# Feature-interaction tower: the second transfer held for six gathers, and 36 units as three F32R products

**Trace summary.** The page is one execution under the profiler, slowest core; times in us unless marked ns, Lnnn a source line. Parts: engine busy times, 40 slices in busy tenths (PEclk is TensorE's granted clock), DMA queues, the critical chain, the costliest instruction groups (busy, mean ns, idle before and its releaser), DMA issues.

```text
span 212.3 us, 3081 instructions; the slowest of 8 cores (210.3 to 212.3 us)
## 1 busy us (share of the span) xinstructions
PE 190.1 (90%) x570; PEld 95.7 (45%) x570; DVE 162.2 (76%) x762; ACT 143.8 (68%) x953; POOL 38.7 (18%) x47
## 2 busy tenths in 40 slices
PE   0015999999899999999999999999999999999975
PEld 0004345445355444554454544544544545444554
DVE  0000797999767999979989979899799998899951
ACT  2001126896966788698887968859788789788810
POOL 5656232123213321232223000000000000000000
PEclk9999999999999999999999999999999999999988
DMA  7999999999999999999999999999999960000000
GB/s 158 290 321 306 320 376 311 333 332 330 336 333 337 336 327 338 326 323 322 323 326 343 333 340 309 315 346 312 336 343 326 346 211 3 0 2 0 2 3 0
DMA packets 7201, 56.13 MB, mean 264 GB/s; under 512 B 1776, under 2 KB 2289, under 8 KB 4110
## 3 DMA queue, kind: packets, MB, share of 16 engines
q1 hardware_dynamic: 5902, 53.31, 74.5%
q0 software_dynamic: 1280, 2.62, 5.2%
HBM read 55.93 MB, written 0.00 MB: 263 GB/s over the span
## 4 chain that ended last, share of the span: by engine, by line
PE 81%; DMA 6%; DVE 4%; ACT 4%; POOL 2%; issue 1%; DVEq 0%
PE psum L420 73%; DMA x<-tbl,idx 5%; ACT psum L305 4%; DVE psum L331 3%; PE psum L399 3%; PE psum L377 2%; POOL x L279 2%; PE psum L447 2%; DMA idx<-ids 1%; DVE psum L324 1%; PE psum L391 1%; PE psum L384 0%; PE psum L454 0%; ACT xT L291 0%; ACT hT L297 0%
## 5 line engine op out<-in xcount | busy, mean ns | idle before, releaser
L420 PE MATMUL psum<-k_raw,xT 128*128 128x512 f32 (+3 forms) x440 | 175.3, 551 | 0.0
L305 ACT ACTIVATE psum<-psum 128x128 f32<-128x128 f32 x460 | 120.4, 262 | 33.9 <-DVE psum L324 32.1
L420 PEld LDWEIGHTS psum<-k_raw,xT 128*128 128x128 f32 x440 | 79.1, 194 | 78.6 <-issue 71.1
L331 DVE SCALAR_TENSOR_TENSOR psum<-psum,x 128x128 f32<-128x128 f32 x320 | 82.9, 324 | 35.2 <-issue 21.2
L324 DVE TENSOR_TENSOR psum<-psum,x 128x512 f32<-128x512 f32 x115 | 81.6, 714 | 8.0 <-PE psum L420 6.4
L305 ACT ACTIVATION_READ_ACCUMULATOR psum<-psum 128x1 f32 x460 | 85.6, 186 | 0.0
L279 POOL DMA_INDIRECT x<-tbl,idx x40 | 37.9, 947 | 74.9 <-DMA k_raw<-kernels 67.4
L331 DVE DVE_READ_ACCUMULATOR psum<-psum,x 128x1 f32 x320 | 44.9, 140 | 0.0
L377 PE MATMUL psum<-ident,x 128*128 128x128 f32 x39 | 9.8, 307 | 18.4 <-DMA x<-tbl,idx 17.4
L291 ACT ACTIVATE xT<-psum 128x128 f32<-128x128 f32 (+2 forms) x25 | 8.1, 324 | 23.7 <-PE psum L377 22.1
L377 PEld LDWEIGHTS psum<-ident,x 128*128 128x128 f32 x39 | 5.6, 148 | 28.0 <-issue 22.3
(11 more groups left out here) (11 smaller groups left out, 3.4 us busy)
## 6 DMA issues: line engine op xcount, KB each, us to landing
k_raw<-kernels SPq DMA_DIRECT2D x24, 2048.0 KB, 14.3
w<-W SPq DMA_DIRECT2D x6, 256.0 KB, 13.5
k_raw<-kernels SPq DMA_DIRECT2D x3, 256.0 KB, 7.2
x<-tbl,idx POOLq DMA_INDIRECT x40, 8.4
w<-W SPq DMA_DIRECT2D x1, 512.0 KB, 12.2
w<-W SPq DMA_DIRECT2D x1, 56.0 KB
idx<-ids SPq DMA_DIRECT2D x1, 20.0 KB, 1.6
bias<-b SPq DMA_DIRECT2D x1, 2.0 KB
```

Source lines behind the costliest of these rows:

```text
L305: last = nc.scalar.activation(products, products, ACT.Copy, accum_out=h[:, DENSE + p:DENSE + p + 1])
L331: last = nc.vector.scalar_tensor_tensor(dots, dots, 1.0, x[:, i, :], ALU.mult, ALU.mult, accum_out=h[:, DENSE + p:DENSE + p + 1])
L420: last = nc.tensor.matmul(bank_cols(bank(u), n * EMBED, (n + pairs) * EMBED), xT[:, field_slot(j), :], k_raw[:, c % RAW, cols], start=True ...
```

**Timings so far.**

- time, median of 3 runs: 215.01 us (214.31 to 215.75)
- profiled execution, its time / slowest core's span: 214.52 / 212.3 us
- busy over the span: PE, DVE, ACT, POOL: 190.1, 162.2, 143.8, 38.7 us
- busy from 100 to 120 us: PE, DVE, ACT, POOL: 20.00, 18.44, 16.97, 4.71 us
- busy share of DMA, 10 to 160 us: 0.98 to 1.00
- DMA rate in slices 2 to 32 of 40: 290 to 376 GB/s

**Computes.**

```python
# e: [1024, 40, 128], one row gathered from each of 40 tables
row, col = all pairs i < j of 40 fields                    # 780 pairs
z = einsum('bnd,end,bne->bn', e[:, row], kernel, e[:, col])  # kernel [128, 780, 128]
h = concatenate([z, dense_ctx], axis=1)                    # [1024, 796]
h = maximum(h @ W_top1 + b_top1, 0)                        # [1024, 512]
h = maximum(h @ W_top2 + b_top2, 0)                        # [1024, 256]
y = h @ W_top3                                             # [1024, 1]
```

**Modification.** Transfers of the interaction kernels are now 4, 4, 8, 8, ... units, with three of one unit at the end; the second one waits until six fields are gathered. The first twelve gathers are issued without a wait, the others after later transfers. Every fourth unit from 31 to 171 (36 units) is computed from high and low parts: ScalarE writes the high part of the unit's columns and of the transposed fields as F32R, GpSimd subtracts to get the low parts, and TensorE adds high x high, high x low and low x high in PSUM. GpSimd issues gathers and subtractions in the order of the unit that needs them. ScalarE's share of the summing goes from 62 to 57 per cent.

```diff
-RAW = 7
+LOAD_SIZES = [4, 4] + [8] * ((UNITS - sum([4, 4]) - 3) // 8) + [1] * 3
+RAW = 56
 IN_FLIGHT = 2
+HELD, GATHERS_AHEAD = 1, 6
+SPLIT_RANGE = (31, 172, 4)
+SPLITS = 3
+SPLIT_LEAD = 5
+LOW_LEAD = 4
+GATHER_LEAD = 16
-GATHERS_FIRST = 6
-GATHER_EARLY = 6
+GATHERS_FIRST = 12
+GATHERS_AFTER = (0, 0, 3, 3, 3, 3, 2)
-ACT_SHARE = 62
+ACT_SHARE = 57
...
+            for l, (u, n) in enumerate(LOADS):
+                if u + n > RAW:
+                    sp.wait_ge(dots_ready, u + n - RAW)
+                if l >= IN_FLIGHT:
+                    sp.wait_ge(k_loaded[l - IN_FLIGHT], 16)
+                if l == HELD:
+                    sp.wait_ge(gathered[GATHERS_AHEAD - 1], 16)
+                sp.dma_start(raw_cols(u, 0, n * COLS),
+                             kernels[:, u * COLS:(u + n) * COLS]).then_inc(k_loaded[l], 16)
...
+            def low_of_fields(g):
+                f, fields = field_slot(GROUPS[g][0]), len(GROUPS[g])
+                pool.wait_ge(x_high_ready, x_splits_through(g))
+                nc.gpsimd.tensor_tensor(xT_low[:, f:f + fields, :].rearrange("p f b -> p (f b)"),
+                                        xT[:, f:f + fields, :].rearrange("p f b -> p (f b)"),
+                                        xT_high[:, f:f + fields, :].bitcast(F32).rearrange("p f b -> p (f b)"),
+                                        ALU.subtract).then_inc(x_low_ready, 1)
+
+            def low_of_unit(n):
+                pool.wait_ge(k_high_ready, n + 1)
+                nc.gpsimd.tensor_tensor(k_low[:, n % SPLITS, :], raw_cols(SPLIT_UNITS[n]),
+                                        k_high[:, n % SPLITS, :].bitcast(F32), ALU.subtract).then_inc(k_low_ready, 1)
+
+            work = sorted([(gathered_before(f), 0, f) for f in range(FIELDS)]
+                          + [(transposed_before(g) + 1, 1, g) for g in range(len(GROUPS)) if x_is_split(g)]
+                          + [(u - LOW_LEAD, 2, n) for n, u in enumerate(SPLIT_UNITS)])
...
+                    if x_is_split(n):
+                        nc.scalar.activation(xT_high[:, f:f + fields, :].rearrange("p f b -> p (f b)"), source,
+                                             ACT.Copy).then_inc(x_high_ready, 1)
...
+            def high_of_unit(n):
+                u = SPLIT_UNITS[n]
+                act.wait_ge(k_loaded[load_of(u)], 16)
+                if n >= SPLITS:
+                    act.wait_ge(dots_ready, SPLIT_UNITS[n - SPLITS] + 1)
+                nc.scalar.activation(k_high[:, n % SPLITS, :], raw_cols(u), ACT.Copy).then_inc(k_high_ready, 1)
...
                 if ACT_SUMS[u]:
...
+                    while rounded < len(SPLIT_UNITS) and SPLIT_UNITS[rounded] - SPLIT_LEAD <= u:
+                        high_of_unit(rounded)
+                        rounded += 1
                     sum_unit(u)
...
+                if u in SPLIT_UNITS:
+                    s = SPLIT_UNITS.index(u)
+                    pe.wait_ge(x_low_ready, x_splits_through(split_needs(u)))
+                    pe.wait_ge(k_low_ready, s + 1)
...
+                    if u in SPLIT_UNITS:
+                        high, low = k_high[:, s % SPLITS, start:stop], k_low[:, s % SPLITS, start:stop]
+                        nc.tensor.matmul(out, xT_high[:, field_slot(j), :], high, start=True, stop=False)
+                        nc.tensor.matmul(out, xT_high[:, field_slot(j), :], low, start=False, stop=False)
+                        last = nc.tensor.matmul(out, xT_low[:, field_slot(j), :], high, start=False, stop=True)
```

More of the change, by code:

```diff
@@ L21 @@
 F32 = mybir.dt.float32
+F32R = mybir.dt.float32r
 I32 = mybir.dt.int32
@@ L33 @@
 COLS = UNIT * EMBED
-CHUNK = 8
-CHUNK_COLS = CHUNK * COLS
 UNITS = PAIRS // UNIT
[L37 to L40, removed]
 BLOCKS = -(-IN1 // PART)
-RAW = 7
+LOAD_SIZES = [4, 4] + [8] * ((UNITS - sum([4, 4]) - 3) // 8) + [1] * 3
+RAW = 56
 IN_FLIGHT = 2
+HELD, GATHERS_AHEAD = 1, 6
 RING = 6
+SPLIT_RANGE = (31, 172, 4)
[3 more added lines that the diff above has]
+GATHER_LEAD = 16
 MISC_BANK, H1_BANK, Y_BANK = 6, 7, 0
@@ L50 @@
 FIELD_SLOTS = 12
-GATHERS_FIRST = 6
-GATHER_EARLY = 6
+GATHERS_FIRST = 12
+GATHERS_AFTER = (0, 0, 3, 3, 3, 3, 2)
 FIRST_FIELDS = 8
+SMALL_AT, W2_AT = 3, 20
 X_LEADS = {0: 1, 1: 3, 2: 4, 4: 6}
 Z_LAG = 10
-ACT_SHARE = 62
+BLOCK_LAG = 4
+ACT_SHARE = 57
 ACT_FROM = 7
@@ L103 @@
 ACT_SUMS = act_units()
+SPLIT_UNITS = list(range(*SPLIT_RANGE))
 def by_dve_through(u):
@@ L130, in field_slot, with load_of @@
     return f % FIELD_SLOTS
-def k_loaded_value(c):
-    return 16 * (c // RAW + 1)
+LOADS = [(sum(LOAD_SIZES[:l]), n) for l, n in enumerate(LOAD_SIZES)]
+def load_of(u):
+    return max(l for l, (first, _) in enumerate(LOADS) if first <= u)
 GROUPS = ([(1, 2)] + [(f,) for f in range(3, 20)] + [(f, f + 1) for f in range(20, 28, 2)]
@@ L148, in transposed_before, with gathered_before, fields_of, x_is_split @@
     return max(first_use(g) - lead, transposed_before(g - 1) if g else 0, 0)
+def gathered_before(f):
+    return 0 if f == 0 else transposed_before(min(g for g in range(len(GROUPS)) if f in GROUPS[g])) - GATHER_LEAD
+def fields_of(units):
+    return {j for u in units for _, j in unit_pairs(u)}
+def x_is_split(g):
+    return bool(fields_of(SPLIT_UNITS) & set(GROUPS[g]))
+def x_splits_through(g):
+    return sum(x_is_split(v) for v in range(g + 1))
+def split_needs(u):
+    return max(g for g in range(len(GROUPS)) if fields_of([u]) & set(GROUPS[g]))
 def block_pairs_end(q):
@@ L172, in gather_after @@
         return None
-    return 0 if n < GATHER_EARLY else 1 + (n - GATHER_EARLY) // 2
+    l = 0
+    while n >= GATHERS_AFTER[min(l, len(GATHERS_AFTER) - 1)]:
+        n -= GATHERS_AFTER[min(l, len(GATHERS_AFTER) - 1)]
+        l += 1
+    return l
 def tower(nc, dense_ctx, ids, tables, kernels, W1, b1, W2, b2, W3, y):
@@ L186, in tower @@
         xT = sb("xT", [PART, FIELD_SLOTS, PART])
-        k_raw = sb("k_raw", [PART, RAW, CHUNK_COLS])
+        xT_high = sb("xT_high", [PART, FIELD_SLOTS, PART], F32R)
+        xT_low = sb("xT_low", [PART, FIELD_SLOTS, PART], F32R)
+        k_raw = sb("k_raw", [PART, RAW * COLS])
+        k_high = sb("k_high", [PART, SPLITS, COLS], F32R)
+        k_low = sb("k_low", [PART, SPLITS, COLS], F32R)
         h = sb("h", [PART, IN1])
@@ L205, in tower @@
         dense_loaded = sem("dense_loaded")
-        k_loaded = [sem(f"k_loaded{s}") for s in range(RAW)]
-        k_last_loaded = [sem(f"k_last_loaded{n}") for n in range(LAST_UNITS)]
+        k_loaded = [sem(f"k_loaded{l}") for l in range(len(LOADS))]
         w1_loaded = [sem(f"w1_loaded{q}") for q in range(BLOCKS)]
@@ L213, in tower @@
         x_ready = sem("x_ready")
+        x_high_ready = sem("x_high_ready")
+        x_low_ready = sem("x_low_ready")
+        k_high_ready = sem("k_high_ready")
+        k_low_ready = sem("k_low_ready")
         block_ready = sem("block_ready")
@@ L229, in bank_cols, with raw_cols @@
             return psum[:, b * COLS + start:b * COLS + stop]
+        def raw_cols(u, start=0, stop=COLS):
+            return k_raw[:, (u % RAW) * COLS + start:(u % RAW) * COLS + stop]
         block = ctx.enter_context(nc.Block())
@@ L239, in _ @@
             sp.dma_start(idx[:, :], ids).then_inc(ids_loaded, 16)
[L240 to L254, removed]
+            for l, (u, n) in enumerate(LOADS):
[7 more added lines that the diff above has]
+                             kernels[:, u * COLS:(u + n) * COLS]).then_inc(k_loaded[l], 16)
+                if l == SMALL_AT:
                     sp.dma_start(bias1[:, :], b1).then_inc(bias_loaded, 16)
@@ L257, in _ @@
                     sp.dma_start(h[:, 0:DENSE], dense_ctx).then_inc(dense_loaded, 16)
-                if c % 3 == 2 and c // 3 < BLOCKS:
-                    load_w1(c // 3)
-                if c == LAST - 4:
+                if l >= SMALL_AT and (l - SMALL_AT) % 3 == 0 and (l - SMALL_AT) // 3 < BLOCKS:
+                    load_w1((l - SMALL_AT) // 3)
+                if l == W2_AT:
                     sp.dma_start(w2[:, :, :], W2.rearrange("(c p) n -> p c n", p=PART)).then_inc(w_loaded, 16)
@@ L274, in _, with gather @@
             pool.wait_ge(ids_loaded, 16)
-            for f in range(FIELDS):
+            def gather(f):
                 c = gather_after(f)
                 if c is not None and (f == GATHERS_FIRST or c > gather_after(f - 1)):
-                    pool.wait_ge(k_loaded[c % RAW], k_loaded_value(c))
+                    pool.wait_ge(k_loaded[c], 16)
                 nc.gpsimd.indirect_dma_start(
@@ L282, in _ @@
                 ).then_inc(gathered[f], 16)
+            def low_of_fields(g):
[12 more added lines that the diff above has]
+                          + [(u - LOW_LEAD, 2, n) for n, u in enumerate(SPLIT_UNITS)])
+            for _, kind, n in work:
+                if kind == 0:
+                    gather(n)
+                elif kind == 1:
+                    low_of_fields(n)
+                else:
+                    low_of_unit(n)
         @block.scalar
```

(31 more changed lines are left out.)

**After the run.** Change in run time: +8.9%.

The changed kernel takes 233.8 us against 215.0 us, 1.089 times the kernel before, with a 95% interval of 1.085 to 1.092. The profiled execution took 234.4 us and its slowest core's span is 232.6 us (212.3 before). Busy times over the span are PE 191.4, DVE 164.0, ACT 155.0 and POOL 92.8 us, so PE and DVE have hardly more work than before and stand idle for some 20 us longer. In all that follows, executions and cores with a slower clock on part of the chip are left out, which leaves a single execution of some kernels (marked so).

The account below looks back on a forecast made before the run. TensorE was taken to bound the kernel from about 25 us on, and the gathered rows its start. From 215 us, 6 came off for the start and 6 for the split units: 203 us, range 197 to 209.

Parts of the forecast that it names:

- an F32R pass costs TensorE little more than half of an fp32 instruction: Split units on TensorE: an F32R product takes one cycle a column against two per fp32 instruction; three passes 0.64 us against 0.86.
- the way to slower that it named: Split units: F32R takes two cycles a column, three passes 1.29 us, 15.5 us more, 224.5 us; slower by over 1% 0.06.
- the first units would start near 10 us: Start: with a 1 MB first transfer, first fields land near 6 us, the sixth near 11.5, unit 0 starts near 10.
- unit 8 would follow near 22.5 us: Start: units 8 to 15 land near 22.5 us; unit 8 started at about 29.5 before, so some 7 us come off.
- The rest of the forecast gain at the start: Start: some 7 us come off, 1 us of it is left for later gathers, so 6 us are counted.
- 1 us lost to later gathers: Start: 1 us of the 7 is left for fields 12 and later, whose gathers again queue behind 2 MB transfers.
- giving 6 us: Steady stretch: 36 split units give back 36 x 0.22 = 8 us on TensorE, of which 6 are counted.
- the step that took only 2 us away for waits: Steady stretch: nearly full VectorE and the chain ScalarE, GpSimd, TensorE lose some gain in waits; 6 of 8 us counted.
- the nine sums moved from ScalarE to VectorE: Steady stretch: VectorE sums nine units more, each 0.33 us more, so 3 us on 162 in a window of about 172.

**Why the prediction was wrong.**

It forecast 203 us (197 to 209) and a faster kernel; the kernel took 233.8 us against 215.0. One of its mechanisms was right, that an F32R pass costs TensorE little more than half of an fp32 instruction, and the way to slower that it named, a pass as dear as the fp32 instruction, did not happen.

**The main cause is the place of one gather.** The prediction said that the first units would start near 10 us and that unit 8 would follow near 22.5 us, so that 7 us come off. It put nothing for the rows that VectorE needs first, as if their gather still came first. The change sorts GpSimd's work by a key, and field 0 has the key 0 while fields 1 to 12 have negative ones. Its gather goes out thirteenth, at 26.88 us, behind one that waits for the third transfer, and its rows come at 37.22 us. Field 0 is never transposed, so TensorE's first products start on time, at 10.55 us; but VectorE multiplies by it in its very first sum and waits for it before anything else. Six PSUM banks take six units, and TensorE then stands 13.56 us. With that one key altered so that field 0 goes first, VectorE started at 13 to 14 us and the kernel took 224.3 us, 9.5 us less. Without the split units the same alteration was worth 11.2 us (228.1 against 216.9). In the kernel before, moving that gather alone from first to thirteenth cost 8.7 us. So it is about half of the 18.8 us. The start path has two heads, the fields that TensorE transposes and the one that VectorE reads, and the prediction followed only the first.

**The rest of the forecast gain at the start is not there either.** With field 0 first and no split units the kernel took 216.9 us, 1.010 times the kernel before, not 6 us less. VectorE began 7 us earlier, but by the first block transpose nothing of it was left (56.2 to 60.7 us over the cores against 56.6 to 58.4). The step that failed is that unit 8 follows near 22.5 us, with its transfer landed by then and 1 us lost to later gathers. The transfer of units 8 to 15 landed at 26.4 to 29.2 us over the cores, and unit 8 started at 27.2 to 30.7 us, against 29.0 to 31.0 in the kernel before. The prediction let DMA stand almost idle until the sixth field was there; the second and third transfers then left together near 12 us, gathers went out beside them, and from 19.9 us on the fourth shared the engines (core 5).

Two things spent the lead on TensorE, told here for core 5. One is waits for gathers: field 7's was issued at 11.79 us, as the held transfer was let go, and the field was transposed at 21.43 us, with TensorE idle for 4.11 us; field 12's, tied to the third transfer, left at 28.45 instead of 20.63 us and held TensorE for 2.52 us, until 36.70 us, where the same point was at 34.74 us before. The other is the clock, which the prediction left out: behind each of the two pauses the granted clock was at about half (0.50 to 0.53 from 21 to 27 us, 0.52 from 37 to 39 us), and the work there took 4.3 us longer than in the kernel before, whose granted clock stayed at 1.00. All eight cores were at 0.50 from 21 to 24 us, and core 5 and one more again from 38 to 40 us; from 16 to 56 us the mean was 0.87 to 0.91 over the cores. A start that is held up by a chain of landings is only as early as the last link, and a late link can cost again in the clock. That the hold on the second transfer speeds up six fields and delays the links behind them is read from these rows; no run took the hold alone away.

**The 36 split units cost time instead of giving 6 us.** Their price on TensorE was sized nearly right: the prediction guessed 0.64 us for three passes, and they start 0.23 to 0.24 us apart, about 0.7 us a unit against 0.86 us, so 36 units could give back about 6 us and not 8. What failed is the step that took only 2 us away for waits. From the first to the fifth block transpose the change takes 123.2 us on a typical core and the kernel before 118.25. The high copy of 0.62 us on ScalarE and the subtraction of 1.27 us on GpSimd follow each other. ScalarE, in its own order, makes the copy five units ahead of the unit or less (ahead of the next unit that it sums itself), behind its earlier sums, while TensorE may run up to six units ahead of the sums. When the sums lag by the whole ring, copy and subtraction start when TensorE could already begin the unit, and up to four gathers of 1.21 us each stand in GpSimd's order as well. TensorE then waits for the low part, 7.1 us in nine waits on the slowest core, and hands the hole on to VectorE and ScalarE, whose lag delays the next copy. With field 0 first and the copy made eight units ahead instead of five, nothing else altered, these waits fell from 5.9 to 0.8 us on the same core, the stretch from the first to the fifth block transpose took 114.4 us instead of 123.0, and the kernel took 214.9 us instead of 224.3. That is 3.9 us less than the stretch takes in the kernel before: the split units do pay once their copies are early, with less than the 6 us forecast. The late copy is shown as the cause by this run; that the hole is handed on is read from the order of the kernel, beside the weight loads' waits for ScalarE's sums, which fell from 8.7 to 0.5 us.

**No cost in itself:** the nine sums moved from ScalarE to VectorE, on which the prediction spent 3 us of work. Without split units, a share of 57 and of 62 per cent for ScalarE gave 1.008 and 1.010 times the kernel before, intervals overlapping. With split units the share was not altered.

Put together, from the kernel before: 1.9 us for the new start in the right order, 7.4 us for the split units with a lead of five and the share of 57 per cent, 9.5 us for field 0, which is 18.8 us. The last two were read in steps (215.0, 216.9, 224.3, 233.8); in the other order, field 0 before the split units, they are 11.2 and 5.7 us. Part of this split rests on single executions (224.3, 228.1, 214.9, 224.7), beside stretches that agree between the cores of a kernel.

What stays open: why the rows that the field-0-first kernels wait for at the start land up to 4.7 us apart between cores (field 7 is transposed at 18.8 to 23.5 us). No run was made for it, nor one that tells the held transfer, the later gathers and the clock apart in the start.

**What to carry to other kernels.**

When a list of issues is re-sorted, print the new order and look for every consumer's first wait in it: a transfer that one engine skips may be another engine's first need, and a ring of six banks hides its absence for six units only. When work moves to a chain over two in-order engines ahead of the bound one, give it a lead longer than the ring in which those engines may lag, plus the chain's own time (here 0.62 + 1.27 us, and 4.8 us of gathers in between); a lead inside the ring turned a cheaper product into waits (five units ahead with a ring of six; eight were enough, and six and seven were not tried). Then price a faster start by the last landing that the steady part needs, not by the first, and ask what TensorE's clock does in the pauses between.

**What the runs showed of the hardware.**

- **A gather's landing depends on what is queued.** In the kernel with field 0 first and no split units, up to 60 us, a gather took this long from issue to landing (min, median, max):

```profile
DMA to landing us min/median/max: 2.5/8.4/12.0
```

  The quiet DMA before the held transfer gives the small figure, and the gather of field 0 behind two transfers in the changed kernel took 10.32 us. The Trainium skill, "Trainium Kernel Development and Optimization", section "Key Constraints", says that DMAs issued from different engines' queues run on the same 16 DMA engines and interleave; the trace agrees in that gathers of GpSimd slow down with SyncE's transfers in flight.

- **A pause costs again after it ends.** The windows of the changed kernel's slowest core show the granted clock (the last three numbers are the clock, the DMA share and GB/s):

```profile
20.00:30.00 10.00, 4.54 (x12) 2.18 (x10) 0.00 (x0) 0.55 (x2) 3.52 (x4) 0.67 0.97 314
30.00:40.00 10.00, 1.62 (x4) 1.26 (x5) 2.78 (x23) 0.00 (x0) 3.07 (x4) 0.50 0.97 319
40.00:60.00 20.00, 18.92 (x47) 8.23 (x46) 18.00 (x102) 11.71 (x78) 3.77 (x4) 0.88 1.00 329
```

  While TensorE stood, from 24.8 to 38.38 us, the clock went to 0.50 of full speed, the 1.2 GHz level. It was still at 0.50 from 38 to 44 us, when work had begun again, and at 1.00 from 46 to 48 us. A transpose took

```profile
41.95 0.42 PE L466 MATMUL psum<-ident,x 128*128 128x128 f32 x1
...
49.09 0.27 PE L466 MATMUL psum<-ident,x 128*128 128x128 f32 x1
```

  It had been at 0.50 from 18 to 24 us too, behind a wait of 3.61 us for a gather. The Trainium skill, "TensorE: Matmul & The Clock Gate", section "What's actually happening", names 1.2 GHz for the idle engine and 2.4 GHz for the busy one, and the trace agrees.

- **GpSimd's subtraction** of 128x512 elements took 1.26 to 1.29 us in 36 cases, 1.27 us on average. The Trainium skill, "GPSIMD Engine Reference", section 3.1, puts an operation with two inputs at about 2.6 cycles an element; at the 1.2 GHz of its example an estimate from that page is 512 x 2.6 / 1.2 GHz = 1.11 us, and the trace lies 0.16 us above it. VectorE's own 128x512 product was not slowed: 716 ns on average with these subtractions beside it, 714 ns before.
